# Preparation of the layers 2 to 4 of a conditioned residual stack: four TensorE stages instead of six

### What is the reference?

```python
# layer 1: mixture of experts, the top 2 of 8 for each batch, and a shared expert
x = x + sum_e(dense_w[b, e] * mlp(x, skill[e])) + mlp(x, shared)      # gelu(x G) * (x U), then D
# layer 2: a base product and a low-rank one for each expert (rank 16), mixed by cond
x = x + x W_base^T + b_base + 2 * einsum('btc,erc,eor,be->bto', x, As, Bs, cond)
# layer 3: eight masked matrices mixed by cond
x = x + x (sum_g cond[b, g] * weight[g] * mask)^T + bias
# layer 4: one expert for each batch, by argmax of cond
x = x + (silu(x W_up^T + b_up) * (x W_gate^T + b_gate)) W_down^T + b_down
```

### What does the change do?

Bs is turned as it is, once, in place of two mixed copies. The condition goes onto As instead: VectorE makes a column cond_own (for each of the 128 rows of As the condition of its expert, from the identity) in three small operations in the prepare of steps 6 to 8, and GpSimd multiplies As by it into as_mix. Bs·As is then one product of 256 columns. b1's way through A2 leaves TensorE: GpSimd multiplies mix_acc by a row of b1 (one more load, 64 KB as it lands), VectorE sums it up and adds b1 and b2. The turns of up and gate of batch 0 move to the stage of Q, those of batch 1 to the stage of the down weights. Declarations are left out of the diff.

```diff
@@ -184,7 +192,10 @@
         act_result_ready, dve_result_ready = sem("act_result_ready"), sem("dve_result_ready")
 
 
-        (ST_BS, ST_A, ST_Q, ST_UGT0, ST_UGT1, ST_DNT) = range(6)
+        ST_BS, ST_A, ST_Q, ST_LAST = 0, 1, 2, 5
+        (BS_TURNED, A_TURNED, Q_MADE, UG0_TURNED, UG1_TURNED, DN_TURNED) = range(1, 7)
+        OWN_STEP = ROUTE_STEPS + 1
+        L1_LOADS = 6
 
         def f32(ap):
 
...
@@ -272,6 +283,7 @@
             with nc.allow_non_contiguous_dma(reason="128 single values"):
                 sp.dma_start(b1_col[:, :], b_base.rearrange("(o a) -> o a", a=1)).then_inc(l1_in, 16)
                 sp.dma_start(b2_col[:, :], bias.rearrange("(o a) -> o a", a=1)).then_inc(l1_in, 16)
+            sp.dma_start(b1_row[:, :], b_base.partition_broadcast(P)).then_inc(l1_in, 16)
             sp.dma_start(as_sb[:, :], As.rearrange("e r c -> (e r) c")).then_inc(l1_in, 16)
             sp.dma_start(bs_sb[:, :, :], Bs.rearrange("e o r -> o e r")).then_inc(l1_in, 16)
             sp.dma_start(base_sb[:, :], W_base).then_inc(l1_in, 16)
...
@@ -318,6 +330,9 @@
                 nc.gpsimd.tensor_tensor(mix_acc[:, :, :], mix_prod[:, :, 0, :],
                                         mask_sb[:, :].unsqueeze(1).to_broadcast([P, B, P]),
                                         ALU.mult).then_inc(masked_ready, 1)
+                pool.wait_ge(masked_ready, 1)
+                nc.gpsimd.tensor_tensor(b1_prod[:, :, :], mix_acc[:, :, :], b1_row[:, :].unsqueeze(1).to_broadcast([P, B, P]),
+                                        ALU.mult).then_inc(b1_prod_ready, 1)
 
             for c in range(2):
                 cols = slice(c * P, (c + 1) * P)
...
@@ -329,12 +344,12 @@
             split_weight(0, DOWN)
             for m in range(3):
                 split_weight(1, m)
-            pool.wait_ge(l1_in, 16 * 5)
+            pool.wait_ge(l1_in, 16 * L1_LOADS)
             pool.wait_ge(cond_in, 16)
+            pool.wait_ge(own_step, 3)
             for b in range(B):
-                nc.gpsimd.tensor_tensor(bs_mix[:, b, :, :], bs_sb[:, :, :],
-                                        cond_all[:, b, :].unsqueeze(2).to_broadcast([P, E, R]),
-                                        ALU.mult).then_inc(bs_mix_ready, 1)
+                nc.gpsimd.tensor_tensor(as_mix[:, b, :], as_sb[:, :], cond_own[:, b:b + 1].to_broadcast([P, P]),
+                                        ALU.mult).then_inc(as_mix_ready, 1)
             nc.gpsimd.tensor_tensor(base_sb[:, :], base_sb[:, :], ident[:, :], ALU.add).then_inc(base_ready, 1)
             for m in range(3):
                 split_weight(2, m)
...
@@ -384,24 +399,26 @@
 
             def prepare(n):
                 if n == PREP + ST_BS:
-                    act.wait_ge(prep_mm, ST_BS + 1)
-                    nc.scalar.activation(bsT[:, :, :], work_ps[0][:, 0:B * P], ACT.Copy, scale=LORA_SCALE).then_inc(bsT_ready, 1)
+                    act.wait_ge(prep_mm, BS_TURNED)
+                    nc.scalar.activation(bsT[:, :], work_ps[0][:, 0:P], ACT.Copy, scale=LORA_SCALE).then_inc(bsT_ready, 1)
                 k = n - EXPERT
                 if 0 <= k < 3 * (SETS - 1):
                     split_weight(1 + k // 3, k % 3)
 
             def leave_work_banks(n):
 
+                def leave_upgate(b, count):
+                    act.wait_ge(prep_mm, count)
+                    nc.scalar.activation(upgateT_hi[:, b, :], work_ps[1 - b][:, :], ACT.Copy).then_inc(upgateT_hi_ready, 1)
+
                 if n == PREP + ST_Q:
-                    act.wait_ge(prep_mm, ST_Q + 1)
+                    act.wait_ge(prep_mm, Q_MADE)
                     nc.scalar.activation(Q_hi[:, :, :], work_ps[0][:, 0:B * P].rearrange("p (b d) -> p b d", b=B),
                                          ACT.Copy).then_inc(Q_hi_ready, 1)
-                for b in range(B):
-                    if n == PREP + ST_UGT0 + b:
-                        act.wait_ge(prep_mm, ST_UGT0 + b + 1)
-                        nc.scalar.activation(upgateT_hi[:, b, :], work_ps[1 - b][:, :], ACT.Copy).then_inc(upgateT_hi_ready, 1)
-                if n == PREP + ST_DNT:
-                    act.wait_ge(prep_mm, ST_DNT + 1)
+                    leave_upgate(0, UG0_TURNED)
+                if n == PREP + ST_LAST:
+                    leave_upgate(1, UG1_TURNED)
+                    act.wait_ge(prep_mm, DN_TURNED)
                     nc.scalar.activation(downT_sp[:, :, :, 0, :], work_ps[1][:, :].rearrange("p (b c d) -> p b c d", b=B, c=HC),
                                          ACT.Copy).then_inc(downT_hi_ready, 1)
 
...
@@ -567,11 +584,30 @@
             def prepare(n):
                 if 1 <= n <= ROUTE_STEPS:
                     route_weights(n - 1)
+                if n == OWN_STEP:
+                    dve.wait_ge(ident_ready, 1)
+                    nc.vector.tensor_reduce(own_expert[:, :], ident[:, :].rearrange("p (e r) -> p e r", e=E), AX.X,
+                                            ALU.add).then_inc(own_step, 1)
+                if n == OWN_STEP + 1:
+                    dve.wait_ge(own_step, 1)
+                    nc.vector.tensor_tensor(own_prod[:, :, :], cond_all[:, :, :],
+                                            own_expert[:, :].unsqueeze(1).to_broadcast([P, B, E]), ALU.mult).then_inc(own_step, 1)
+                if n == OWN_STEP + 2:
+                    dve.wait_ge(own_step, 2)
+                    nc.vector.tensor_reduce(cond_own[:, :], own_prod[:, :, :], AX.X, ALU.add).then_inc(own_step, 1)
+                if n == PREP - 1:
+                    dve.wait_ge(l1_in, 16 * L1_LOADS)
+                    nc.vector.tensor_tensor(b12_col[:, :], b1_col[:, :], b2_col[:, :], ALU.add).then_inc(b12_ready, 1)
+
+            def leave_upgate(b):
+                dve.wait_ge(upgateT_hi_ready, b + 1)
+                nc.vector.tensor_tensor(upgateT_lo[:, b, :], work_ps[1 - b][:, :], f32(upgateT_hi[:, b, :]),
+                                        ALU.subtract).then_inc(upgateT_lo_ready, 1)
 
             def leave_work_banks(n):
 
                 if n == PREP + ST_A:
-                    dve.wait_ge(prep_mm, ST_A + 1)
+                    dve.wait_ge(prep_mm, A_TURNED)
                     nc.vector.tensor_tensor(A2[:, :, :], work_ps[0][:, B * P:2 * B * P].rearrange("p (b o) -> p b o", b=B),
                                             ident[:, :].unsqueeze(1).to_broadcast([P, B, P]),
                                             ALU.add).then_inc(A2_ready, 1)
...
@@ -583,20 +619,22 @@
                     dve.wait_ge(Q_hi_ready, 1)
                     nc.vector.tensor_tensor(Q_lo[:, :, :], work_ps[0][:, 0:B * P].rearrange("p (b d) -> p b d", b=B),
                                             f32(Q_hi[:, :, :]), ALU.subtract).then_inc(Q_lo_ready, 1)
-                    nc.vector.tensor_tensor(x3_col[:, :], work_ps[0][:, B * P:B * P + B], b2_col[:, 0:1].to_broadcast([P, B]),
+                    leave_upgate(0)
+                if n == PREP + ST_Q + 1:
+                    dve.wait_ge(b1_prod_ready, 1)
+                    nc.vector.tensor_reduce(b1_mix[:, :], b1_prod[:, :, :], AX.X, ALU.add).then_inc(b1_mix_ready, 1)
+                if n == PREP + ST_Q + 2:
+                    dve.wait_ge(b1_mix_ready, 1)
+                    dve.wait_ge(b12_ready, 1)
+                    nc.vector.tensor_tensor(x3_col[:, :], b1_mix[:, :], b12_col[:, 0:1].to_broadcast([P, B]),
                                             ALU.add).then_inc(x3_col_ready, 1)
-                for b in range(B):
-                    if n == PREP + ST_UGT0 + b:
-                        dve.wait_ge(upgateT_hi_ready, b + 1)
-                        nc.vector.tensor_tensor(upgateT_lo[:, b, :], work_ps[1 - b][:, :], f32(upgateT_hi[:, b, :]),
-                                                ALU.subtract).then_inc(upgateT_lo_ready, 1)
-                if n == PREP + ST_DNT:
+                if n == PREP + ST_LAST:
+                    leave_upgate(1)
                     dve.wait_ge(downT_hi_ready, 1)
                     for b in range(B):
                         nc.vector.tensor_tensor(downT_sp[:, b, :, 1, :],
                                                 work_ps[1][:, b * HC * P:(b + 1) * HC * P].rearrange("p (c d) -> p c d", c=HC),
                                                 f32(downT_sp[:, b, :, 0, :]), ALU.subtract).then_inc(downT_lo_ready, 1)
-                if n == PREP + ST_DNT:
                     for b in range(B):
                         dve.wait_ge(l3_in[b], 16 * 6)
                     dve.wait_ge(x3_col_ready, 1)
...
@@ -784,20 +822,24 @@
                 down_high(n)
                 down_low(n)
 
+            def turn_upgate(b):
+                pe.wait_ge(l3_in[b], 16 * 6)
+                for k in range(2 * HC):
+                    last = nc.tensor.transpose(work_ps[1 - b][:, k * P:(k + 1) * P], upgate_raw[:, b, k, :], ident[:, :])
+                last.then_inc(prep_mm, 1)
+
             def prepare(n):
                 if n == PREP + ST_BS:
 
```

(51 more changed lines are left out.)

### What did one profiled run look like?

How to read it: one execution, slowest core, us unless ns; L and a number is a source line. 1 busy time by engine, 2 the same in 40 slices (tenths; PEclk the granted TensorE clock), 3 DMA queues, 4 the chain that set the end, 5 groups by cost and what they waited for, 6 DMA issues and landing times.

```text
span 74.2 us, 1158 instructions
## 1 busy us (share of the span) xinstructions
PE 69.1 (93%) x332; PEld 56.6 (76%) x332; DVE 50.7 (68%) x97; ACT 48.6 (66%) x91; POOL 32.6 (44%) x35
## 2 busy tenths in 40 slices
PE   4999999999999999999999999999999999997910
PEld 3866888888888888888888888888888866995900
DVE  0079997997667648647918667999629667879520
ACT  0759798777777788594543774774557969294340
POOL 3044606669859999999993000000000004266000
PEclk9999999999999999999999999999999999999996
DMA  0886488989968760000000000000000000000034
GB/s 3 217 278 213 88 303 155 277 286 330 245 167 252 245 204 17 0 0 0 0 0 0 0 0 9 0 0 0 0 0 0 0 0 0 0 0 0 0 113 170
DMA packets 9909, 6.63 MB, mean 89 GB/s; under 512 B 2864, under 2 KB 8624, under 8 KB 9904
## 3 DMA queue, kind: packets, MB, share of 16 engines
q1 hardware_dynamic: 9472, 6.30, 28.9%
q10 hardware_dynamic: 432, 0.27, 1.2%
HBM read 6.04 MB, written 0.52 MB: 89 GB/s over the span
## 4 chain that ended last, share of the span: by engine, by line
PE 90%; DVE 3%; ACT 2%; issue 0%
PE acc_ps L771 8%; PE acc_ps L780 7%; PE up_ps L748 7%; PE up_ps L751 7%; PE acc_ps L773 7%; PE up_ps L755 7%; PE gate_ps L748 6%; PE gate_ps L751 6%; PE gate_ps L755 5%; PE gate_ps L925 4%; PE work_ps L751 2%; PE work_ps L755 2%; PE work_ps L748 2%; PE acc_ps L727 2%; DVE hid_hi L654 1%; DVE hid_late L644 1%
## 5 line engine op out<-in xcount | busy, mean ns | idle before, releaser
L303 POOL TENSOR_TENSOR w_lo<-w_raw,w_hi 128x512 fp32r<-128x512 f32 x13 | 16.6, 1289 | 6.1 <-ACT w_hi L372 4.6
L680 DVE SCALAR_TENSOR_TENSOR up_ps<-up_ps,w_route,gelu 128x512 f32<-128x512 f32 x16 | 12.1, 759 | 10.4 <-PE up_ps L755 8.4
L470 ACT ACTIVATE gelu<-gate_ps 128x512 f32<-128x512 f32 x18 | 10.7, 596 | 11.7 <-PE gate_ps L755 11.7
L609 DVE TENSOR_TENSOR hid_lo<-up_ps,hid_hi 128x512 fp32r<-128x512 f32 x24 | 16.3, 681 | 1.0 <-ACT hid_hi L477 1.0
L477 ACT ACTIVATE hid_hi<-up_ps 128x512 fp32r<-128x512 f32 x24 | 14.2, 593 | 0.2 <-DVE up_ps L675 0.2
L347 POOL TENSOR_TENSOR hid_lo<-scratch,hid_hi 128x512 fp32r<-128x512 f32 x1 | 1.3, 1289 | 22.7 <-ACT hid_hi L440 22.7
L771 PE MATMUL acc_ps<-hid_hi,w_hi 128*128 128x512 f32 x24 | 9.6, 399 | 0.0
L780 PE MATMUL acc_ps<-hid_lo,w_hi 128*128 128x512 f32 x24 | 9.4, 393 | 0.0
L748 PE MATMUL up_ps<-xT_hi,w_hi 128*128 128x512 f32 x24 | 9.4, 391 | 0.0
L751 PE MATMUL up_ps<-xT_hi,w_lo 128*128 128x512 f32 x24 | 9.3, 390 | 0.0
L773 PE MATMUL acc_ps<-hid_hi,w_lo 128*128 128x512 f32 x24 | 9.3, 389 | 0.0
(11 more groups left out here) (169 smaller groups left out, 130.4 us busy)
## 6 DMA issues: line engine op xcount, KB each, us to landing
w_raw<-n_L_cond_skill_gate_dram SPq DMA_DIRECT2D x4, 256.0 KB, 3.6
w_raw<-in_L_cond_skill_up_dram SPq DMA_DIRECT2D x4, 256.0 KB, 4.2
w_raw<-n_L_cond_skill_down_dram SPq DMA_DIRECT2D x4, 256.0 KB, 5.0
mix_w<-in_L_cond_weight_dram SPq DMA_DIRECT2D x1, 512.0 KB, 3.9
w_raw<-_L_cond_shared_down_dram SPq DMA_DIRECT2D x1, 256.0 KB, 4.0
x_tok<-in_x_dram SPq DMA_DIRECT2D x1, 256.0 KB, 4.1
upgate_raw<-in_L_cond_W_up_dram SPq DMA_DIRECT2D x2, 128.0 KB, 3.8
upgate_raw<-in_L_cond_W_gate_dram SPq DMA_DIRECT2D x2, 128.0 KB, 3.7
```

The costliest lines, as they stand in the source:

```text
L303: nc.gpsimd.tensor_tensor(w_lo[:, s, m, :], w_raw[:, s, m, :], f32(w_hi[:, s, m, :]), ALU.subtract).then_inc(w_lo_ready[s][m], 1)
L470: nc.scalar.activation(gelu[:, n % 2, :], gate_bank(n)[:, :], ACT.Gelu_apprx_tanh).then_inc(gelu_ready, 1)
L609: nc.vector.tensor_tensor(hid_lo[:, n % RING, :], up_ps[n % UPS][:, :], f32(hid_hi[:, n % RING, :]), ALU.subtract).then_inc(hid_lo_ready, 1)
L680: op = nc.vector.scalar_tensor_tensor(up, up, w_route[:, b, k:k + 1], gelu[:, n % 2, :], ALU.mult, ALU.mult)
```

### How fast was the old version?

| what | value |
|---|---|
| time, median of 3 runs (lowest to highest) | 76.55 us (76.04 to 77.96) |
| the profiled execution: time, span | 75.98 us, 74.2 us |
| busy share PE, PEld, DVE, ACT, POOL | 93%, 76%, 68%, 66%, 44% |
| chain that ended last | PE 90%, DVE 3%, ACT 2% |
| GpSimd's split of a weight (w_lo, L303), 128x512 | 1289 ns mean, six in a row in 7.52 us |
| GpSimd's base_sb (L338) | 0.46 us |
| one step of nine matmuls, later on (46.84 to 48.88 us) | 2.04 us |
| TensorE's granted clock, in 40 slices of 1.855 us | 0.9 or more in 39, 0.6 in the last |

### What was expected?

The prediction took the kernel to be bound by TensorE, with 90% of the span on the chain of waits. It summed stall, clock and saving as 4.5 + 1.8 - 0.5 = 5.8 us, predicting 82.3 us, range 80.3 to 83.6.

### What happened to the run time?

Change in run time: +7.9%.

The changed kernel takes 82.25 us (median of 4 runs, 82.15 to 82.53) against 76.41 us before (4 runs, 76.04 to 77.96): a ratio of 1.0788, with a 95% interval of 1.0731 to 1.0844. It is slower by nearly 6 us. The profiled execution took 82.31 us, with a span of 80.5 us against 74.2.

What follows compares the result with a forecast made beforehand.

Steps and rivals of the forecast that it cites:

- The mechanism: GpSimd's as_mix waits for VectorE's cond_own, everything behind it is late, and TensorE waits for mix_acc in step 13.
- a stall of 4.5 us: TensorE in step 13: wants mix_acc at about 34.0 us, gets it at 38.4, so waits about 4.5 us.
- a clock term of 1.8: TensorE behind the stall: its clock falls, some 3.6 us of work run at half speed, another 1.8 us.
- a saving of 0.5: TensorE's queue: b1's matmuls (0.34 us) and one of two Bs turns (about 0.11 us) go, together about 0.5 us.
- both of its ends: Stall in step 13: GpSimd stands still until about 24.2 us, mix_acc ends at 38.4; TensorE wants it at about 34.0.
- the weights of the next experts keep ahead: Loads: weights of the next experts stay ahead, since TensorE is late too; no time was added for them.
- a fall some 2.5 us after TensorE's last work: Clock in the last slice before the change: fell some 2.5 us after TensorE's last work; a 4.5 us stall should do likewise.
- The merged Bs·As product: TensorE: the merged product has as many columns as before; no saving was counted for it.
- The way to the other side: VectorE's three small operations done well ahead of step 8, only the saving left: 76.0 us; faster by over 2% 0.03, within 2% 0.05.

### Why was the prediction right, and where its terms were off?

The main cause of the loss is shown from both sides. The change puts a wait for VectorE's cond_own in the middle of GpSimd's in-order queue, at a point the queue had reached at 16.68 us; cond_own comes at 24.97. Everything behind it, the mix of layer 3 among it, is some 7 us late, more than the 1.9 us that it had to spare (mix_acc done at 32.05 us, wanted at 33.99), and TensorE stands idle for 4.34 us in step 13, and the lower clock behind that costs another 1.6 us. With only the two as_mix operations moved behind the products of the mix, the kernel took 75.92 us, a ratio of 0.991 to before; with only a wait of nearly that length (7.46 us against 8.33) put into the kernel before, it took 82.57 us, a ratio of 1.078 like that of the whole change (1.079).

- The forecast was 82.3 us, from a stall of 4.5 us, a clock term of 1.8 and a saving of 0.5. Measured: 82.25. The mechanism is the one forecast; that the total fits to 0.1 us is in part luck. The three terms as measured give 4.34 + 1.6 - 0.7 = 5.2 us and not 5.8, while the two profiled executions are 6.3 us apart (82.31 and 75.98 us). Of the difference 0.9 us lie ahead of step 12, which TensorE began at 30.07 instead of 29.19 us, and for that the forecast had no term.
- The stall, forecast 4.5 us: right in size (4.34), but both of its ends were placed too early. cond_own was put at 24.2 us and mix_acc at 38.4; they came at 24.97 and 39.15. TensorE was put at the wait at about 34.0 us and got there at about 34.9 (39.21 less 4.34). What was overlooked is that in this execution TensorE would lose 0.8 us in step 7, behind a later load of the second expert's weights, and begin step 8 at 21.88 instead of 21.03 us; VectorE's three operations hang on the same steps as TensorE, so both ends moved together and the difference stayed.
- That lost 0.8 us was no term of the sum. The forecast had the weights of the next experts keep ahead; that held behind the stall, where TensorE waited for no weight, but not ahead of it. The profile of that execution puts the loss down to those weights of the second expert, behind the new load of b1's row: their issue moved from 12.64 to 13.72 us, and ScalarE waited 2.09 us. It is not a steady cost of the row: with as_mix moved and the row loaded in the same place ScalarE waited 0.17 us, and with as_mix moved the row loaded late gave 75.72 us and the row loaded early 75.92. What made that one load so late is not shown.
- The clock, forecast 1.8 us from 3.6 us of work at half speed: right in kind, a little large. The slow stretch lasted from 39.9 to 43.6 us, at a granted clock of 0.54. With TensorE fed 38 matmuls of zeros during the wait, its granted clock in the 4.8 us behind it was 1.00 instead of 0.64, and the kernel took 80.62 us. That is 1.6 us less. When the clock would fall was read wrongly: from the end of the trace before the forecast took a fall some 2.5 us after TensorE's last work, but here the granted clock stood at 1.00 through all 4.34 us of idle time and fell only when TensorE had been at work again for 0.7 us.
- The saving on TensorE, forecast 0.5 us: somewhat small. With as_mix moved, the change is 0.9% quicker than before (0.5% to 1.3%), 0.7 us. In the two traces, from the start of step 12 to that of step 18, the kernel before takes 44.70 - 29.19 = 15.51 us and the reordered one 44.79 - 29.97 = 14.82. b1's matmuls were 0.34 us of it, a turn of Bs 0.11; the remaining 0.2 us show in the steps whose stages were merged, by two entries into a stage fewer, which no run took apart. The merged Bs·As product brought next to nothing, as forecast: 0.43 us before the next matmul against 0.45 for the products of before.
- The way to the other side, cond_own done well ahead of step 8, was priced at 76.0 us. No run moved VectorE's operations; the reordered kernel takes the same wait away from the other end, and came out at 75.92.

### What carries over to other kernels?

Before a wait is added to an in-order queue, look up when the queue reaches that point and when the producer will have got there. The price is that difference, less the idle time that the queue has behind that point anyway and less the slack of whoever reads what stands behind it, however small the operation is. Here 8.3 us of waiting became 7.1 us of delay for mix_acc, since GpSimd had stood idle for 1.1 us between its splits before, and 4.34 us of idle TensorE, since mix_acc had 1.9 us to spare and TensorE itself came 0.9 us later. Put an operation as late in its queue as its own reader allows: two operations of 0.76 us together, moved back in one queue, turned a ratio of 1.079 into 0.991. And a stall on TensorE can cost its idle time and then the clock: here 4.34 us of waiting cost 1.6 us more.

### What did the hardware show that was not expected?

In the changed kernel TensorE's clock did not fall during the wait. The granted clock was 1.00 in the whole stretch from 34.40 to 39.20 us, the first gate matmul behind the wait still took 0.23 us on the chain, the second 0.27, and only then came 0.43. In the profiled execution of the kernel before with the added wait, the longest of its four, the stretch of the wait already shows 0.87, and the first 128x512 matmul behind it is slow. With one profiled execution of each, what decides where the fall comes is not shown. But a clock still at 1.00 at the end of a wait does not mean that the wait was free.

Nor does a granted clock of 1.00 alone show that TensorE works at full rate. In the kernel with as_mix moved, four 128x512 matmuls of step 0 began at 5.90, 6.32, 6.75 and 7.18 us, 0.43 us apart, and the granted clock from 5.30 to 7.70 us is 1.00; in the changed kernel the same matmuls were some 0.24 us apart, from 5.88 us on. In the six profiled executions TensorE begins step 2 between 8.30 and 9.20 us, though its queue is the same up to there. A few tenths of a microsecond between two kernels are best read from the same steps of both traces, as the saving was here, and the rate of TensorE from its matmuls beside the granted clock.
